# Order of the projection, of the bias sums and of the last FFN's tiles in a fused two-layer transformer kernel

**Profiler page.** How to read it: one execution, slowest core, us unless ns; L and a number is a source line. 1 busy time by engine, 2 the same in 40 slices (tenths; PEclk the granted TensorE clock), 3 DMA queues, 4 the chain that set the end, 5 groups by cost and what they waited for, 6 DMA issues and landing times. The chain is left out here.

```text
span 2369.3 us, 43167 instructions; the slowest of 8 cores (2361.7 to 2369.3 us)
## 1 busy us (share of the span) xinstructions
PE 2045.5 (86%) x12872; PEld 813.1 (34%) x12960; DVE 1915.2 (81%) x2603; ACT 1580.2 (67%) x1980; POOL 502.0 (21%) x374
## 2 busy tenths in 40 slices
PE   4799999999987588889999999998774988898998
PEld 2333333333322244432222223222432444444444
DVE  5759999999999599847778999991666888887886
ACT  2569999999999255558888888897542333433332
POOL 0101011101000434202221333331321222222221
PEclk9899999999999799999999999999986999999999
DMA  8541011101020622113332654324664011001000
GB/s 187 182 54 45 1 44 45 44 1 44 36 37 1 124 87 75 63 53 83 83 84 94 143 134 115 108 90 112 222 195 95 19 37 36 19 36 37 24 31 28
DMA packets 119359, 174.68 MB, mean 74 GB/s; under 512 B 71616, under 2 KB 75712, under 8 KB 118992
## 3 DMA queue, kind: packets, MB, share of 16 engines
q1 hardware_dynamic: 79872, 148.85, 20.4%
q0 software_dynamic: 39264, 23.07, 6.8%
HBM read 136.11 MB, written 44.70 MB: 76 GB/s over the span
## 5 line engine op out<-in xcount | busy, mean ns | idle before, releaser
L607 DVE TENSOR_TENSOR a_msk<-a_psS,a_emask 128x1024 f32<-128x1024 f32 x512 | 589.0, 1216 | 45.6 <-PE a_psS L778 25.9
L702 ACT ACTIVATE a_ebf<-a_msk 128x1024 bf16<-128x1024 f32 x512 | 523.5, 1050 | 32.0 <-DVE a_msk L607 13.9
L707 ACT ACTIVATE a_ebf<-a_psS 128x1024 bf16<-128x1024 f32 x512 | 502.3, 1030 | 46.6 <-PE a_psS L778 36.8
L777 PE MATMUL a_psS<-a_qb,a_kb 64*128 64x512 bf16 x1024 | 392.9, 384 | 72.7 <-ACT a_ebf L707 41.7
L788 PE MATMUL a_pA<-a_ebf,c_v_all 128*64 128x512 bf16 x1024 | 396.7, 387 | 17.1 <-ACT a_ebf L702 16.8
L789 PE MATMUL a_pA<-a_ebf,c_v_all 128*64 128x512 bf16 x1024 | 398.2, 389 | 0.0
L778 PE MATMUL a_psS<-a_qb,a_kb 64*128 64x512 bf16 x1024 | 396.4, 387 | 0.0
L794 PE MATMUL a_pB<-a_ebf,c_ones 128*64 128x512 bf16 x1024 | 390.5, 381 | 0.0
L793 PE MATMUL a_pB<-a_ebf,c_ones 128*64 128x512 bf16 x1024 | 388.8, 380 | 0.6 <-ACT a_lsum L691 0.2
L747 PE MATMUL a_pj<-c_u_fm,c_wqk 128*64 128x512 bf16 x960 | 333.1, 395 | 17.5 <-ACT a_kb L646 4.0
L749 PE MATMUL a_pj<-c_u_fm,c_wqk 128*64 128x512 bf16 x960 | 334.8, 396 | 0.0
(11 more groups left out here) (165 smaller groups left out, 3436.9 us busy)
## 6 DMA issues: line engine op xcount, KB each, us to landing
xs<-r_xt SPq DMA_DIRECT2D x32, 512.0 KB, 3.5
a_emask<-a_gtab SPq DMA_DIRECT2D x16, 992.0 KB, 6.8
p_wch<-f_wd SPq DMA_DIRECT2D x32, 352.0 KB, 4.0
p_wch<-f_wg SPq DMA_DIRECT2D x22, 512.0 KB, 5.1
p_wch<-f_wu SPq DMA_DIRECT2D x22, 512.0 KB, 4.3
r_xt<-x SPq DMA_DIRECT2D x16, 512.0 KB, 4.1
r_xt<-xs SPq DMA_DIRECT2D x16, 512.0 KB, 4.6
f_xt<-xs SPq DMA_DIRECT2D x16, 512.0 KB, 3.3
```

The lines of the kernel that those rows point to most:

```text
L607: v.tensor_tensor(m3, p3, e3, ALU.mult).then_inc(mk, 1)
L702: s.activation(out=ebf[g % NE][:], in_=msk[g % NM][:], func=AF.Exp).then_inc(ex, 1)
L707: s.activation(out=ebf[g % NE][:], in_=psS[g % 2][:], func=AF.Exp, scale=np.float32(0.125)).then_inc(ex, 1)
L777: pe.matmul(psS[g % 2][:, 0:512], k[0:64, ksl], q[0:64, qsl], start=True, stop=True, tile_position=(0, 0))
```

**Old kernel.**

| | us |
|---|---|
| median of 3 runs | 2373.18 (2369.45 to 2376.43) |
| the profiled execution | 2370.86 |
| its span on the slowest core | 2369.3 |
| PE busy | 2045.5 (86%) |
| DVE busy | 1915.2 (81%) |
| ACT busy | 1580.2 (67%) |
| POOL busy | 502.0 (21%) |

**Task.**

```python
x = x + attn0(layernorm(x))     # 16 heads of 64; scores times a sum of two decays p**|i-j|; softmax; V; Wo; + bo
x = x + ffn0(layernorm(x))      # rows and weight rounded to an fp6 grid in blocks of 32; x @ W.T + bias
u = layernorm(x)
x = x + layernorm(u + attn1(u)) * gamma + beta        # plain softmax attention, 16 heads of 64
u = layernorm(x)                # last FFN: blocks of 16 rounded to an fp4 grid, in activations and weights
x = x + q(silu(q(u) @ q(Wg).T) * (q(u) @ q(Wu).T)) @ q(Wd).T      # Wg, Wu: 2816 x 1024, Wd: 1024 x 2816
```

**Patch.**

- In the heads of layer 1, one projection group of a block has its first five chunks at step 2 of 16 (just behind the reciprocals) and the other three at steps 3 to 5; the other group has one chunk at each of the steps 8 to 15. Layer 0 keeps its places.
- The seven operations of a rounding unit are spread otherwise: 11 operations in each of the first 20 half blocks, then 8, where there were 9 throughout. The copies of even half blocks come two operations earlier, and GpSimd's share of the units is given by a table.
- The first q and k weights of layer 1 are loaded at the end of the heads of layer 0, not at the start of rows0.
- In rows0 GpSimd's sum of the FFN bias waits for the rounded tile (`xq`), where it waited for the normalised tile (`ua`).
- In rows1 six weight rows are in flight in place of four, one share further ahead; the wait for gamma and beta stands later; the last two tiles are not stored but stay in SBUF.
- The last FFN starts with those two tiles (14, 15, then 0 to 13) and has four x buffers in place of three; 13 slabs of the down weight lie in the first region and are turned in the last FFN, where there were 12. Some semaphores of its VectorE code are merged, which is not shown.

```diff
 SB_LOW, SB_END = 16512, 229344
-ND = 12
+ND = 13
...
     prep = Prep(nc, "p0_", cm.wo_at, [(f0_w, f0_stg, NC, D, D)], D, quant_fp6, 32)
-    heads(nc, dv, "a0_", 0, cm, dA, x0, prep)
 NG = 2 * T - 1
-PROJECT_AT = [(), (), (0,), (1,), (2, 3), (4,), (5,), (6, 7)]
+PROJECT_AT = [[(0, c) for c in cs] for cs in ((), (), (0,), (1,), (2, 3), (4,), (5,), (6, 7))] * 2
+PROJECT_AT = PROJECT_AT[:8] + [[(1, c) for _, c in cs] for cs in PROJECT_AT[8:]]
+PROJECT_BY_RECIP = [[], [], [(0, c) for c in range(5)], [(0, 5)], [(0, 6)], [(0, 7)], [], []] + [[(1, c)] for c in range(8)]
+LOAD_AT = [0, 0, 3, 15, 28, 38, 47, 57]
 GROUPS = [(1, 0), (0, 0), (1, 1), (1, 2), (1, 3), (0, 1), (0, 2), (0, 3)]
 
 
-def heads(nc, dv, pre, layer, cm, dram, x_d, prep):
+def heads(nc, dv, pre, layer, cm, dram, x_d, prep, next_qk=()):
     ctx = ExitStack()
...
-                for u in range(11 * (hp - 2) - 8 if hp > 2 else 0, 11 * (hp - 2) + 3):
+                for u in range(*LOAD_AT[hp - 1:hp + 1]):
                     prep.gpsimd_unit(g, u)
             if hp >= 2:
...
                             [:, :, hp * 128:(hp + 1) * 128]).then_inc(w_in[hp % 2], 16)
         if layer == 0:
-            for b in range(20, 32):
+            for b in range(20, 28):
+                bias(b)
+            g.wait_ge(qk, 8 * NHP)
+            for n in range(2):
+                for j, src in enumerate(next_qk):
+                    g.dma_start(out=wqk[n][:, j * D:(j + 1) * D].rearrange("p (c f) -> p c f", c=NC),
+                                in_=src.ap().rearrange("(c p) f -> p c f", p=128)
+                                [:, :, n * 128:(n + 1) * 128]).then_inc(w_in[n], 16)
+            for b in range(28, 32):
                 bias(b)
         if layer == 1:
-            for u in range(58, len(prep.units)):
+            for u in range(LOAD_AT[-1], len(prep.units)):
                 prep.gpsimd_unit(g, u)
             g.wait_ge(qk, 8 * NHP)
...
                     weigh(h // 2 - 1)
-                advance(units, 7)
-                if h < 56:
+                rest = 9 if h < 20 else 6
+                if h % 2 == 0 and h < 56:
+                    advance(units, rest - 2)
                     qk_copy(8 + h)
+                    advance(units, 2)
+                else:
+                    advance(units, rest)
+                    if h < 56:
+                        qk_copy(8 + h)
             for _ in units:
                 pass
...
                 if g < NSTEP - 64:
-                    for c in PROJECT_AT[g % 8]:
-                        qk_project(8 + g // 8, c)
+                    for d, c in (PROJECT_AT, PROJECT_BY_RECIP)[layer][g % 16]:
+                        qk_project(8 + g // 16 * 2 + d, c)
             if g >= LAG:
...
 
         def ffn_bias(t):
-            g.wait_ge(ua, t + 1)
+            g.wait_ge(xq, t + 1)
             g.tensor_tensor(xt[t % NX][:], xt[t % NX][:], fbb[:], ALU.add).then_inc(xf, 1)
 
         g.dma_start(out=wv[:].rearrange("p (c f) -> p c f", c=NC),
                     in_=dC["wvT"].ap().rearrange("(c p) f -> p c f", p=128)).then_inc(wv_in, 16)
-        for hp in range(2):
-            for j, src in enumerate((dC["wqT"], dC["wkT"])):
-                g.dma_start(out=cm.wqk[hp][:, j * D:(j + 1) * D].rearrange("p (c f) -> p c f", c=NC),
-                            in_=src.ap().rearrange("(c p) f -> p c f", p=128)
-                            [:, :, hp * 128:(hp + 1) * 128]).then_inc(cm.qk_in[hp], 16)
         g.dma_start(out=cm.bo[:], in_=dC["bo_row"].ap()).then_inc(cm.bo_in, 16)
         g.wait_ge(bo_in, 16)
...
 
-    NX, NS, NPT = 4, 4, 4
+    NX, NS, NPT = 4, 6, 4
     attn, ones, wo, lst, eye = cm.attn, cm.ones, cm.wo[1], cm.lst, cm.eye
+    xt = [sb(f"xt{i}", [128, D], F32) for i in range(NX)]
+    assert sb.at <= DN_AT
     gb = sb("gb", [128, 2 * D], F32)
...
         sp.dma_start(out=gb[:], in_=dram["gb"].ap().broadcast_to([128, 2 * D])).then_inc(gb_in, 16)
-        for n in share(0):
+        for n in (*share(0), *share(1)):
             rows(n)
         for t in range(1, NX - 1):
             load(t)
         for t in range(NT):
             if t + NX - 1 < NT:
                 load(t + NX - 1)
-            for n in share(t + 1):
+            for n in share(t + 2):
                 rows(n)
-            sp.wait_ge(xo, t + 1)
-            sp.dma_start(out=y_d.ap()[t * 128:(t + 1) * 128, :], in_=xt[t % NX][:]).then_inc(st[t % NX], 16)
+            if t < NT - 2:
+                sp.wait_ge(xo, t + 1)
+                sp.dma_start(out=y_d.ap()[t * 128:(t + 1) * 128, :], in_=xt[t % NX][:]).then_inc(st[t % NX], 16)
         for i in range(NX):
-            sp.wait_ge(st[i], 16 * (past[i] + NT // NX))
+            sp.wait_ge(st[i], 16 * (past[i] + len(range(i, NT - 2, NX))))
 
     def gpsimd_r1(g):
...
             v.scalar_tensor_tensor(out=xt[t % NX][:], in0=yv[t % 2][:], scalar=lst2[:, c + 14:c + 15], in1=xt[t % NX][:],
                                    op0=ALU.mult, op1=ALU.add).then_inc(xo, 1)
 
-        v.wait_ge(gb_in, 16)
         for t in range(NT):
             c = (t % 2) * 16
...
             if t:
                 finish(t - 1)
+            if t == 0:
+                v.wait_ge(gb_in, 16)
             v.wait_ge(mv, t + 1)
...
         block.tensor(tensor_r1)
     ctx.close()
-    return wgT, wuT
+    return wgT, wuT, [xt[(NT - 2 + i) % NX] for i in range(NX)]
 
...
+    def rows(t):
+        r = (t - 2) % NT * 128
+        return slice(r, r + 128)
+
     def load(sp, t):
-        if t >= 3:
-            sp.wait_ge(st[t % 3], 16 * (t // 3))
-        sp.dma_start(out=xt[t % 3][:], in_=x_d.ap()[t * 128:(t + 1) * 128, :]).then_inc(x_in[t % 3], 16)
+        if t >= 4:
+            sp.wait_ge(st[t % 4], 16 * (t // 4))
+        sp.dma_start(out=xt[t % 4][:], in_=x_d.ap()[rows(t), :]).then_inc(x_in[t % 4], 16)
 
     def sync_f1(sp):
-        load(sp, 0)
-        load(sp, 1)
+        load(sp, 2)
+        load(sp, 3)
         for ic in range(first_down):
             sp.dma_start(out=cm.wdT[0][:, ic * D:(ic + 1) * D], in_=stg_d.ap()[:, ic * 128:(ic + 1) * 128],
                          transpose=True).then_inc(wd_in[ic // 4], 16)
         for t in range(NT):
-            if t + 2 < NT:
+            if t >= 2 and t + 2 < NT:
                 load(sp, t + 2)
             sp.wait_ge(ad, t + 1)
-            sp.dma_start(out=y_d.ap()[t * 128:(t + 1) * 128, :], in_=xt[t % 3][:]).then_inc(st[t % 3], 16)
-        for i in range(3):
-            sp.wait_ge(st[i], 16 * len(range(i, NT, 3)))
+            sp.dma_start(out=y_d.ap()[rows(t), :], in_=xt[t % 4][:]).then_inc(st[t % 4], 16)
+        for i in range(4):
...
```

More of the change, by code:

```diff
@@ L351, in build_fused @@
     prep = Prep(nc, "p0_", cm.wo_at, [(f0_w, f0_stg, NC, D, D)], D, quant_fp6, 32)
-    heads(nc, dv, "a0_", 0, cm, dA, x0, prep)
+    heads(nc, dv, "a0_", 0, cm, dA, x0, prep, (dC["wqT"], dC["wkT"]))
     rows0(nc, cm, dA, dC, x0, x2, f0_stg, f0_b)
@@ L1081, in sem @@
         return nc.alloc_semaphore("r1_" + name)
-    NX, NS, NPT = 4, 4, 4
+    NX, NS, NPT = 4, 6, 4
     attn, ones, wo, lst, eye = cm.attn, cm.ones, cm.wo[1], cm.lst, cm.eye
+    xt = [sb(f"xt{i}", [128, D], F32) for i in range(NX)]
+    assert sb.at <= DN_AT
     gb = sb("gb", [128, 2 * D], F32)
-    xt = [sb(f"xt{i}", [128, D], F32) for i in range(NX)]
     wrow = [sb(f"wrow{i}", [128, D], BF16) for i in range(NS)]
@@ L1271, in ffn1 @@
     NQ = 8
-    (wgT, wuT), first_down = weights, ND
+    (wgT, wuT, xt), first_down = weights, ND
     eye, mh = cm.eye, sb("mh", [128, 1], F32)
     lst = sb("lst", [128, 2 * 16], F32)
-    xt = [sb(f"xt{i}", [128, D], F32) for i in range(3)]
     src = [sb(f"src{i}", [128, 512], F32) for i in range(2)]
@@ L1289, in ffn1 @@
     mh_set, wd_in = sem("mh_set"), [sem(f"wd_in{k}") for k in range(-(-first_down // 4))]
-    x_in, st = [sem(f"x_in{i}") for i in range(3)], [sem(f"stored{i}") for i in range(3)]
-    bn, mean_var, var, rstd = sem("bn"), sem("mean_var"), sem("var_eps"), sem("rstd")
+    x_in, st = [sem(f"x_in{i}") for i in range(4)], [sem(f"stored{i}") for i in range(4)]
+    moments, rstd = sem("moments"), sem("rstd")
     gm, um, sil = sem("gate"), sem("up"), sem("gate_silu")
-    sw, rd, scl, rcp, ys = sem("src_written"), sem("block_max"), sem("scale"), sem("recip"), sem("scaled")
+    sw, rd, scl, ys = sem("src_written"), sem("block_max"), sem("scale_and_recip"), sem("scaled")
     ab, ts, nq, qs = sem("magnitude"), sem("summed"), sem("rounded"), sem("quantised")
@@ L1315, in sync_f1 @@
         for t in range(NT):
-            if t + 2 < NT:
+            if t >= 2 and t + 2 < NT:
                 load(sp, t + 2)
             sp.wait_ge(ad, t + 1)
-            sp.dma_start(out=y_d.ap()[t * 128:(t + 1) * 128, :], in_=xt[t % 3][:]).then_inc(st[t % 3], 16)
-        for i in range(3):
-            sp.wait_ge(st[i], 16 * len(range(i, NT, 3)))
+            sp.dma_start(out=y_d.ap()[rows(t), :], in_=xt[t % 4][:]).then_inc(st[t % 4], 16)
+        for i in range(4):
```

(28 more changed lines are left out.)

**Outcome.** Change in run time: -2.5%.

The kernel takes 2312.2 us after the change (median, 2308.5 to 2317.9), against 2372.1 us before (2369.5 to 2376.4): 60 us less, a ratio (time after over time before) of 0.9746 with a 95% interval of 0.973 to 0.9763. A few executions of the experiments further down ran at a lower granted clock on four or all of the cores; they are counted in the medians given there, which they raise by at most 1.8 us, and left out of the ratios.

What follows compares the result with a forecast made beforehand. Four stages each had their own limit: TensorE after VectorE's rounding in rows0, ScalarE in layer 1's heads, no saturated engine in rows1, store and reload at the boundary. 18+2+12+3+6+7 = 48 us off 2373 gave about 2325, stated as 2328 (2304 to 2356).

Steps and rivals of the forecast that it cites:

- The row stage with the first FFN: In rows0, GpSimd's bias sums stretch VectorE's roundings; moving them saves 18 us, and four weight loads moved away save 2.
- The half: In rows0, only half of the 35 us stretching was counted, 18 us, because TensorE's own work then limits the tile.
- the moved weight loads: Four weight loads moved away from the start of rows0 save about 2 us.
- The strongest way to the other side: In rows0, GpSimd also holds up VectorE's additions from PSUM, 75 us instead of 35; about 2383 us, slower given 0.05.
- Layer 1's heads: ScalarE sets the pace; evening out VectorE's rounding returns 12 us, and projection chunks behind the reciprocals give 3 us.
- VectorE's 94%: VectorE's busy share in layer 1's heads with wide units, against 74% before; ScalarE loses 5% to it over about 230 us.
- The boundary and the second row stage: In rows1, deeper prefetch and two stores fewer give 6 us; keeping both tiles in SBUF removes about 7 us of VectorE idling.
- nothing else changes its length: In the last FFN, beyond the idle time at its boundary, nothing was expected to change its length.
- a discount for overlap: Over the whole kernel, 2328 us was said instead of about 2325, since some gains overlap with waits that will reappear.

**Why the prediction was right, and where its steps were not.**

The forecast was 2328 us (2304 to 2356) from 2373; the kernel takes 2312.2 us, 60 us less. Three parts of the change carry this, each about 20 us: GpSimd's bias sums no longer stretch VectorE's roundings in the first row stage (20.5 us), the heads of layer 1 no longer leave ScalarE waiting for scores (19.1), and the tail waits less for x tiles and weight rows (18.4).

- **The row stage with the first FFN: 20 us forecast, 20.5 measured; this step held.** The forecast was that GpSimd's bias sums stretch VectorE's rounding by 2.2 us a tile, and that about half of the 35 us comes back because TensorE then limits. With the bias sum waiting for the rounded tile, and nothing else changed, the kernel before took 2354.7 us and the stage lost 21.1 us. The two wide roundings went from 2067 and 1698 ns to 1226 ns, and VectorE's wait for TensorE's projection grew from 4.0 to 18 us in all, which is what kept 14 of the 35 us. The half was a guess that came out near, 18 against 20.5. The share given to the moved weight loads, 2 us, does not show. The Trainium skill, page "SBUF — State Buffer", section "SBUF: two separate sides", calls the SBUF port pair that VectorE and GpSimd share an exclusive lock and not a split of bandwidth; of a GpSimd operation that reads SBUF and a VectorE operation with two SBUF inputs, the one that starts first keeps it for the whole instruction, by that page. The trace agrees: the small product, which started during GpSimd's sum, ended at 916.00 us and the sum at 915.95.
- **The strongest way to the other side did not occur.** It was that GpSimd also holds up the additions from PSUM, which would have given 2383 us. They take 1225 ns beside a running sum, as they did alone (1219 and 1224). The Trainium skill, page "SBUF — State Buffer", section "Who interferes with whom", says that a VectorE instruction with at most one SBUF input, outside the 2-port modes, does not contend with GpSimd; these additions read one operand from PSUM and one from SBUF, and the trace agrees.
- **Layer 1's heads: 15 us forecast, 19.1 measured, but the step that divided them failed, and that the sum came near was luck.** It said that VectorE's load with the wide weight units costs 12 us, which the evening out returns, and that the places of the projection chunks give 3. The load was priced at 5% of about 230 us, by a window of 60 us in which ScalarE issued 0.983 activations per us. Over all 230 us of narrow units it issued 0.957, against 0.937 over 300 us of wide ones: 2%, some 6 us of those 300. The new pacing of the rounding, with the chunks in their old places, gave 2.6 us. The new places with the old pacing cost 20.5 us (2396.5 us for the kernel). Together they gave 19.1: after the pacing, the places are worth 16.5 us. The new places finish the first projection of a block at step 5 and start the next at step 8, two steps earlier than before, so the copy between them must come about two steps earlier too. With all copies left at the end of the half block the stage took 622.3 us instead of 588.4; with nine operations in every half block it took 597.6. VectorE's 94% was read as the cause of the slow stretch, but taking load off it returned almost nothing by itself; it is with the new places that the work in front of the copy costs. What the places return is ScalarE's wait for scores, 36.8 us before, 33.8 with the pacing alone and 13.2 after.
- **The boundary and the second row stage: 13 us forecast, 11.8 measured.** The wait for the reloaded tile went from 7.42 to 0.32 us, as forecast. The deeper prefetch was given 6 us together with the stores left out; the changed kernel with four weight rows in flight in place of six had a stage 4.8 us longer, a rough size; the other 7.0 us are the boundary's.
- **The last FFN: "nothing else changes its length" was wrong; it lost 6.6 us.** The fourth x buffer was overlooked. With three, the load of a tile waits for the store of the tile three before it, and VectorE, in order, waited 43.7 us for x tiles; with four it waited 20.8 us. The changed kernel with that wait put back had an FFN of 583.9 us, against 575.5 without it and 582.1 before the change.

The differences of these four stages (20.5, 19.1, 11.8 and 6.6) add up to 58.0 us; the remaining 2.3 us lie in layer 0, where only four weight loads were added, and are within the scatter between cores. So the forecast came out 16 us high, mainly by 6.6 us from the FFN, 4.1 from the heads and 3 from a discount for overlap that was not needed: the stages follow one another, and the first row stage and the tail, each changed alone, gained as much as with the whole change.

**What to carry to other kernels.**

Compare the mean duration of an operation with its shortest one. Here a mean of 1.7 times the shortest led to what GpSimd did at that moment, and the cure was to put GpSimd's work beside operations that read one operand from PSUM or have one input. Read a rate over a window as long as the stretch that it is to speak for: a window of 60 us made a loss of 2% look like 5%. When a producer's work is moved, move the consumer's copy in its own engine's order by as much: here one half of the change cost 20.5 us without the other. Where a tile's buffer is also the source of its store, ask whether the next load into it waits for that store: a fourth buffer was worth 6.6 us here.

**What the runs showed that was not expected.**

A 128x32 operation on VectorE took 939 ns on average instead of 192 ns because it began while a 2.36 us sum ran on GpSimd: in the tile looked at it paid what was left of that sum. VectorE also delays GpSimd: a sum that started 0.02 us behind a wide rounding took 3.42 instead of 2.36 us. The like may be left in layer 1's heads: after the change a 128x64 operation with two SBUF inputs took 631 ns on average there, where the shortest of its line took 187 ns; nothing was tried on it, so its cause is not shown. And one copy in each of 28 blocks, shifted by two operations, moved a stage of 600 us by 33.9 us, 1.2 us a block, because the wait that it causes passes from VectorE to TensorE and on to ScalarE.
